# Causal attention steps of a fused attention and mixture-of-experts kernel: replanning where side products go

### What does this kernel compute?

```python
xn = _layernorm(x)
# causal attention, then window attention, each with a residual
h = xn + global_latent_attn(rmsnorm(xn, norm1_w), ...)
s = h + local_gqa_attn(rmsnorm(h, norm2_w), ...)
# experts: every token through all 8, then weighted
gate, up = jnp.split(einsum('nd,ejd->nej', xn, gate_up_proj) + bias, 2, axis=-1)
act = (clip(up, -7, 7) + 1.0) * min(gate, 7) * sigmoid(1.702 * min(gate, 7))
y = einsum('ned,ne->nd', einsum('nei,edi->ned', act, down_proj) + down_bias, combine)
return x + s * silu(y)
```

### What was edited?

The charge of 60 for masks moves one step earlier in the plan: it falls on the step after whose side work the masks are issued. The planner then places all side tasks anew, as its rules otherwise stand. A second edit gives a step that holds `project0`, holds no task of the chain and whose value products aren't the first of a query block another order: value products, then the projection. The kinds and numbers of instructions stay as they were.

```diff
--- before.py
+++ after.py
@@ -115,7 +115,7 @@
     last = NU + 2
     between = [[] for _ in range(last + 12)]
     chain = {}
-    tensor = [MASKED if u + 1 < NU and UNITS[u + 1][1] == UNITS[u + 1][2] else 0 for u in range(len(between))]
+    tensor = [MASKED if u + 2 < NU and UNITS[u + 2][1] == UNITS[u + 2][2] else 0 for u in range(len(between))]
     vector = [EVACUATED if u - 2 in ENDS else 0 for u in range(len(between))]
     done = {step: -9 for step in Q(0) + Q(1, "stats", "xT")}
 
@@ -187,7 +187,13 @@
     for u in range(last):
         products = [step for step in between[u] if step[-1] in TENSOR_LOAD]
         others = [step for step in between[u] if step[-1] not in TENSOR_LOAD]
-        steps += [("G", u)] + ([("PV", u)] + others + products if u in chain else products + [("PV", u)] + others)
+        first = u < 2 or UNITS[u - 2][1] == UNITS[u - 2][2]
+        if u in chain:
+            steps += [("G", u), ("PV", u)] + others + products
+        elif "project0" in [step[-1] for step in products] and not first:
+            steps += [("G", u), ("PV", u)] + products + others
+        else:
+            steps += [("G", u)] + products + [("PV", u)] + others
     halves = 2 * (B * HU + DOWN_LAG)
     beside = [[] for _ in range(halves)]
     tail = [[("G", u)] + between[u] for u in range(last, ends)]
```

### What did one profiled run look like?

How to read it: one execution, slowest core, us unless ns; L and a number is a source line. 1 busy time by engine, 2 the same in 40 slices (tenths; PEclk the granted TensorE clock), 3 DMA queues, 4 the chain that set the end, 5 groups by cost and what they waited for, 6 DMA issues and landing times.

```text
span 373.7 us, 6169 instructions
## 1 busy us (share of the span) xinstructions
PE 345.0 (92%) x2197; PEld 156.2 (42%) x2197; DVE 296.1 (79%) x715; ACT 242.4 (65%) x306; POOL 11.4 (3%) x30
## 2 busy tenths in 40 slices
PE   7878899899999999989999899999999999999995
PEld 2542233233233333224545445555445554545552
DVE  5897986787765685786999997799995987859774
ACT  1689899999989999995272443624437263463631
POOL 8400000000000000000000000000000000000000
PEclk9999999999999999999999999999999999999999
DMA  5950360002011022095203251030234510301000
GB/s 145 312 127 0 51 249 0 0 19 54 2 45 28 0 55 33 4 230 80 16 10 109 55 113 32 3 112 3 47 42 81 171 41 3 112 0 30 1 2 28
DMA packets 54430, 22.84 MB, mean 61 GB/s; under 512 B 40128, under 2 KB 50032, under 8 KB 54144
## 3 DMA queue, kind: packets, MB, share of 16 engines
q1 hardware_dynamic: 54400, 22.44, 24.9%
HBM read 13.16 MB, written 1.11 MB: 38 GB/s over the span
## 4 chain that ended last, share of the span: by engine, by line
PE 67%; DVE 16%; ACT 11%; issue 6%; POOL 0%; DVEq 0%; ACTq 0%; POOLq 0%
PE ps L816 16%; PE ps L690 13%; PE ps L844 11%; ACT P L917 6%; PE ps L677 5%; PE ps L776 3%; PE ps L632 3%; PE ps L705 2%; DVE P L1299 2%; ACT L945 2%; DVE P L1308 2%; PE ps L664 2%; PE ps L558 2%; ACT P L945 1%; PE ps L759 1%
## 5 line engine op out<-in xcount | busy, mean ns | idle before, releaser
L917 ACT ACTIVATE P<-ps 128x1024 f32<-128x1024 f32 x144 | 134.7, 1043 | 6.7 <-PE ps L677 6.4
L945 ACT ACTIVATE P<-ps,gub 128x512 f32<-128x512 f32 x64 | 43.2, 686 | 60.3 <-PE ps L816 59.2
L690 PE MATMUL ps<-P,v 128*32 128x512 f32 x576 | 76.3, 604 | 0.4 <-DVE oT L1269 0.2
L844 PE MATMUL ps<-P,dnT 128*128 128x512 f32 x128 | 65.5, 595 | 0.0
L1299 DVE TENSOR_SCALAR P<-ps,gub 128x512 f32<-128x512 f32 x64 | 47.7, 745 | 12.1 <-PE ps L816 12.1
L816 PE MATMUL ps<-xh,guh 128*128 128x512 f16 x128 | 48.7, 381 | 6.0 <-ACT P L945 4.4
L1308 DVE SCALAR_TENSOR_TENSOR P<-P,wb 128x512 f32<-128x512 f32 x64 | 43.7, 683 | 6.3 <-ACT P L945 6.1
L816 PE MATMUL ps<-xl,guh 128*128 128x512 f16 x128 | 48.5, 379 | 0.0
L816 PE MATMUL ps<-xh,gul 128*128 128x512 f16 x128 | 48.5, 379 | 0.0
L1311 DVE SCALAR_TENSOR_TENSOR P<-P 128x512 f32<-128x512 f32 x64 | 44.3, 692 | 2.2
L677 PE MATMUL ps<-qkT 32*128 32x512 f16 x288 | 28.5, 383 | 7.2 <-ACT P L917 7.1
(11 more groups left out here) (157 smaller groups left out, 415.5 us busy)
## 6 DMA issues: line engine op xcount, KB each, us to landing
wb<-combine_rows SPq DMA_DIRECT2D x8, 1024.0 KB, 6.1
P<-_L_ffn_gate_up_proj_dram SPq DMA_DIRECT2D x4, 512.0 KB, 6.8
vb<-kz SPq DMA_DIRECT2D x2, 1024.0 KB, 5.6
xs<-in_L_attn_hidden_dram SPq DMA_DIRECT2D x4, 256.0 KB, 3.8
P<-in_L_ffn_down_proj_dram SPq DMA_DIRECT2D x1, 1024.0 KB
qkT<-stk SPq DMA_TRANSPOSE x32, 2.5
kz<-qkT SPq DMA_DIRECT2D x16, 32.0 KB, 2.0
vb<-v SPq DMA_DIRECT2D x32, 9.0 KB, 1.9
```

The lines of the kernel that those rows point to most:

```text
L690: last = nc.tensor.matmul(OB[32 * c:32 * c + 32, :], v[:, b, kt, c, :], P[:, u % 4, c * 512:(c + 1) * 512], start=first, stop=u in ENDS)
L844: nc.tensor.matmul(Y, dnT[:, r, :], up[:, m % 4, :], start=False, stop=r == E * IT - 1).then_inc(s_dn, 1)
L917: nc.scalar.activation(P[:, u % 4, part * 1024:(part + 1) * 1024], PAIR[(2 * u + part) % 3], ACT.Exp, scale=EXP_SCALE).then_inc(s_ex, 1)
L945: nc.scalar.activation(act_in[:, n % 4, :], RING[(2 * n) % 3], ACT.Silu, scale=ALPHA / ACC, bias=gub[:, e, i:i + 1]).then_inc(s_gs, 1)
```

### How long did it take before?

| | |
|---|---|
| median of 3 runs | 375.6 us (375.43 to 376.72) |
| the profiled execution | 375.54 us, its span 373.7 us |
| TensorE matmuls busy | 345.0 us (92% of the span) |
| VectorE busy | 296.1 us (79%) |
| ScalarE busy | 242.4 us (65%) |
| exponentials of the causal units (L917) | 144, 134.7 us busy |
| first and last start of those exponentials | 24.8 us, 168.1 us |
| granted TensorE clock | 1.00 in all stretches |

### What happened to the run time?

About level: a run takes 0.23% more time than it did.

The changed kernel takes 376.5 us (median of 20 runs, 376.05 to 377.87) against 375.56 us (20 runs, 375.1 to 377.09) for the kernel before. The ratio is 1.0023, with a 95% interval of 1.0013 to 1.0033: slower by 0.9 us, a small difference, but outside its uncertainty. Of either kernel 4 of the 20 runs lie 1.3 to 1.4 us above the rest; where the mean granted clock is on record, such runs have 0.991 or less and the rest 0.992 or more. The profiled execution took 376.49 us, with a span of 374.8 us.

The account below looks back on a forecast made before the run. ScalarE's exponentials were taken to bound the causal stretch, with only 6.4 us of waits to win. The forecast was 375.6 - 3.9 (gain) + 0.5 (possible spill into the expert stage) = 372.2 us, between 370.2 and 375.4 us.

Parts of the forecast that it names:

- hides a short wait for its operand and is worth some tenths: Steps with the first projection: placing it later hides a short wait for its operand, worth some tenths of a microsecond.
- gain of 3.4 to 4.4 us from the replanning: Causal stretch: with side work forbidden in the mask gap, 2 to 3 us of ScalarE's waits remain instead of 6.4 us.
- the half microsecond held back for side products in the expert stage: Expert stage: 0.5 us taken off the gain for a side product that may spill there, where it costs its full length.
- Nine of the twelve waits lie right before a diagonal unit; they sum to 5.7 us: Causal stretch: nine of ScalarE's twelve waits for scores, 5.7 of 6.4 us, laid to side work and masks sharing one gap.
- goes to other steps, where 1.0 + 0.4 + 0.66 us is 0.2 us over a pair, which the lead of the scores absorbs: Causal stretch: side work moved out of the mask gap makes other steps 0.2 us longer than a pair, absorbed by the scores' lead.
- Some of the waits will come back elsewhere: Causal stretch: TensorE is almost full and side products stand closer together, so 2 to 3 us of waits remain.
- The instructions and the expert stage: Expert stage: same instructions, TensorE fills it, so it keeps its length and the causal stretch's earlier end carries through.
- the way to a slower kernel that the prediction named: Blocked steps delay chain and local projections; several products (0.4 to 0.9 us each) enter the expert stage: 377.8 us; slower: 0.07.
- A wait at masks that share their gap with a side product: Before diagonal units: value products, side product, masks and scores on TensorE make about 2.5 us against a pair's 1.87 us.

### Why was the prediction wrong?

The forecast was 372.2 us, 3.4 us faster; the kernel takes 376.5 us, 0.9 us slower.

**The main cause of the outcome**, a loss in place of a gain, is the second, small edit, which puts the value products ahead of the first projection. Two projections of a block group share one bank, which VectorE must empty between them. The value products (1.07 us) had covered that. With the new order TensorE waits 0.54 us, 0.39 us and 0.22 us for VectorE in the three steps where the edit applies. With the new charge for masks but the old order, the kernel took 375.28 us: the order costs 1.2 us. With the old order put back only in the step with the wait of 0.54 us it took 375.79 us, so that one step costs 0.7 us. The new order on the old plan costs 1.1 to 1.3 us at equal clock. The prediction said that the later place "hides a short wait for its operand and is worth some tenths". It looked at the wait of 0.6 us for the copied operand and not at who next needs the bank. That wait did go away in one step, but 0.25 us for an exponential and 0.22 us for the bank took its place, and from the scores of unit 17 to those of unit 19 it took 5.01 us instead of 4.99 us. Sign and size were both wrong.

**The gain of 3.4 to 4.4 us from the replanning** did not come, and this is the larger part of the miss: the new charge with the old order gives 0.3 us at most likely, ratio 0.9988 (0.9973 to 1.0003). Of the 4.3 us between forecast and result, 3.6 us are this gain (3.9 us taken, 0.3 us measured) and 1.2 us the order; the half microsecond held back for side products in the expert stage, which was not needed, goes the other way (3.6 + 1.2 - 0.5 = 4.3). The argument for the gain had three steps.

- "Nine of the twelve waits lie right before a diagonal unit; they sum to 5.7 us", and so masks and side work in one gap were held to be their cause. This was right in part. For the longest, 1.30 us before unit 10, taking the side product away changed nothing: in the changed kernel none stands in that gap, and the wait is 1.31 us. The timeline of TensorE in the changed kernel shows what holds it:

```profile
44.53 1.07 PE L696 MATMUL ps<-P,v 128*32 128x512 f32 x8 [1.48 <-DVE oT L1275]
45.52 0.61 PE L670 MATMUL ps<-yT 64*128 64x256 f16 x8
46.07 0.40 PE L683 MATMUL ps<-qkT 32*128 32x512 f16 x4
```

  TensorE waits 1.48 us for VectorE, which had split and copied heads from 40.6 to 43.4 us without a break and emptied the value bank only from 43.8 us on. The kernel before had the same backlog as a wait of 0.86 us before a side product. Leaving out the masks shortens ScalarE's wait there only from 1.75 us (the order edit alone, on the old plan) to 1.24 us, both profiled with the clock low before. The price of all masks bounds what handling them better can win: leaving out all 10.4 us of them won 3.0 us against the median, and 4.4 us against runs with the same low clock. The forecast took 3.9 us for merely moving side work away from them.

- The side product "goes to other steps, where 1.0 + 0.4 + 0.66 us is 0.2 us over a pair, which the lead of the scores absorbs". This is the step that failed. The lead absorbed little: ScalarE's waits before diagonal units fell from 5.7 us to 2.3 us, but those before other units rose from 0.7 us to 4.5 us. By the two plans, 4 side products went one step later and 20 one step earlier, and 10 of these 24 now stand right behind the scores of a diagonal unit. Where scores of a diagonal unit came earlier, the next unit lost part of it again. From unit 14 to 15 the changed kernel gains 0.58 us on the kernel before and then loses 0.31 us, from 41 to 42 it gains 1.35 us (after a loss of 0.56 us one unit before) and then loses 0.58 us, from 63 to 64 it gains 0.54 us and then loses 0.38 us. TensorE is busy for over 18 of 20 us in most of this stretch: work shifted by one step delays other scores instead.

- "Some of the waits will come back elsewhere": 2 to 3 us of ScalarE's waits were expected to remain, and 6.8 us did. I had looked at TensorE's own load only. The new places also change what VectorE has to have done by then. The transposes of a finished query block, one step earlier, wait 0.6 us for its copy (units 28 to 33: 10.43 us with the charge alone, 9.88 us before). A group of router transposes (0.60 us) now stands 17 steps earlier, one score group before an output projection that needs the same bank and waits 0.54 us for the copy (units 46 to 51: 10.48 us against 9.80 us). These two parts lose 1.2 us and eat most of the 1.7 us that the replanning wins in the three other parts (0.79, 0.10 and 0.79 us), the last of which has lost those router transposes. That these waits are what the two parts lost is read from the timelines; no run took them away one by one.

**What held.** The instructions and the expert stage stayed the same: 204.5 us against 204.4 us from the end of the exponentials to the end. No side product spilled into it. So the way to a slower kernel that the prediction named, such a spill, was not what made it slower. A wait at masks that share their gap with a side product was real in part: the one of 1.11 us before unit 42 went away, and before diagonal units 2.3 us are left (0.15 + 0.34 + 1.31 + 0.48).

### What carries over to other kernels?

A wait that stands before a marked instruction is not caused by it until the wait ahead of that on the feeding engine has been read; follow each one back before it is summed, and leave the suspect out once to see the most that it can be worth, comparing runs of equal clock. Where an engine that feeds another is itself nearly full, moving work by one step can move the waits instead of removing them: here 3.4 us went from before the diagonal units and 3.8 us came before others. When two products share a bank, whatever stands between them is the cover for emptying it, so a reordering has to be charged for the cover that it takes away as well as for the wait that it hides.

### What did the runs show of the hardware?

The granted TensorE clock can halve near the start of one execution and not of another of nearly the same program: it stayed at 1.00 in the profile of the kernel before, and fell to 0.50 in the five others. In the profiled execution of the changed kernel (start and end, length, busy time of TensorE, its weight loads, VectorE, ScalarE and GpSimd, granted clock, share and rate of the transfers):

```profile
22.00:26.00 4.00, 2.13 (x24) 1.41 (x23) 3.59 (x19) 3.65 (x6) 0.00 (x0) 1.00 0.49 110
26.00:29.00 3.00, 3.00 (x18) 1.72 (x17) 1.19 (x4) 1.60 (x3) 0.00 (x0) 0.50 0.16 35
```

From 26 to 29 us the clock is at 0.50, that is 1.2 instead of 2.4 GHz, after TensorE had stood still for 1.87 us up to 25.69 us. Four projection products took 1.67 us instead of 0.91 us. The kernel before stood still for 1.85 us at the same place in its profile and kept a clock of 1.00. The Trainium skill, "TensorE: Matmul & The Clock Gate", section "What's actually happening", says that the clock is gated by how busy TensorE has been of late; the low clock behind the idle time agrees, while the kernel before shows that the same idle time need not bring it. The section also says that how many products run at the low clock at the start of a kernel differs from run to run; here, behind an idle time inside a kernel, it differs between profiles too. In the changed kernel a head start was gone behind the dip: its first scores came 0.90 us earlier than before, those of unit 3 0.09 us later. With the charge alone the clock was at 0.50 from 27 to 33 us, and a head start of 0.97 us turned into a lag of 0.8 us at unit 9. The profiled execution of the changed kernel (3 us of low clock) took 376.49 us, no more than its median; those with 6 us and more of it took 376.6 us (charge alone) and 378.4 us (order alone), 1.3 us or more above the undisturbed runs of their kernels. The comparison of kernels by parts was therefore begun at unit 12. Four of 20 runs of the kernel before and four of 20 of the changed kernel lie in the higher group; whether the other edits make the long dip more frequent stays open.
